# Projection with rotation: who normalises, who rotates the last pair, and when the values are stored

**Profile.** One profiled execution on the slowest core, in us unless ns is written; L12 is line 12 of the kernel. 1 busy time (PEld: TensorE's weight loads), 2 busy tenths in 40 slices (PEclk: granted clock), 3 DMA queues, 4 the chain that ended last, 5 costly groups with the idle time before them and its releaser, 6 DMA issues. The chain is left out here.

```text
span 2294.4 us, 45870 instructions
## 1 busy us (share of the span) xinstructions
PE 2084.8 (91%) x17861; PEld 1304.3 (57%) x17861; DVE 1627.3 (71%) x2087; ACT 1334.7 (58%) x2564; POOL 502.1 (22%) x553
## 2 busy tenths in 40 slices
PE   3998689999999999989959998739999999988998
PEld 3887533333333333368858887615555545547888
DVE  7776499999999999467764448947677777626333
ACT  3444248888888888814434453306667776662454
POOL 3000232211321321420021114762211212121110
PEclk9999869999999999989979999959999999999999
DMA  4003742243452632120030002693444555320000
GB/s 138 1 0 148 246 77 44 53 76 63 91 97 49 112 70 51 52 64 1 0 117 1 0 0 72 216 168 59 85 92 79 102 96 96 68 61 19 28 18 28
DMA packets 124667, 162.75 MB, mean 71 GB/s; under 512 B 54456, under 2 KB 77752, under 8 KB 124472
## 3 DMA queue, kind: packets, MB, share of 16 engines
q1 hardware_dynamic: 108168, 122.29, 24.9%
q0 software_dynamic: 15488, 36.22, 5.9%
q10 hardware_dynamic: 816, 1.57, 0.2%
HBM read 95.04 MB, written 63.70 MB: 69 GB/s over the span
## 5 line engine op out<-in xcount | busy, mean ns | idle before, releaser
L1463 DVE TENSOR_REDUCE att_maxes<-att_s_max 128x2 f32<-128x1024 f32 (+2 forms) x832 | 973.9, 1183 | 189.6 <-PE att_s_max L1284 88.8
L1442 ACT ACTIVATE att_probs<-att_s_exp 128x512 f32<-128x512 f32 (+3 forms) x1792 | 888.0, 552 | 242.9 <-PE att_s_exp L1341 117.6
L1365 PE MATMUL att_o_ps<-att_probs,att_v_st 128*32 128x256 f32 (+1 forms) x6912 | 526.2, 376 | 14.9 <-ACT att_o_sb L1421 14.2
L1341 PE MATMUL att_s_exp<-att_q_st,att_k_st 64*128 64x512 f32 (+3 forms) x1792 | 459.5, 474 | 4.8 <-ACT att_probs L1442 3.9
L1301 PE MATMUL att_s_max<-att_k_st,att_q_st 62*128 62x512 f32 (+3 forms) x1792 | 395.5, 418 | 69.3 <-POOL att_k_st L1511 33.3
L1341 PEld LDWEIGHTS att_s_exp<-att_q_st,att_k_st 64*128 64x128 f32 x1792 | 189.7, 184 | 343.6 <-ACT att_probs L1442 295.8
L1365 PEld LDWEIGHTS att_o_ps<-att_probs,att_v_st 128*32 128x32 f32 x6912 | 138.0, 108 | 256.7 <-issue 140.8
L1301 PEld LDWEIGHTS att_s_max<-att_k_st,att_q_st 62*128 62x128 f32 x1792 | 189.2, 194 | 92.7 <-issue 56.9
L1536 POOL TENSOR_TENSOR att_m_parts<-att_m_turned,att_zeros 32x128 fp32r<-32x128 f32 x64 | 28.9, 451 | 531.3 <-ACT att_m_turned L1408 390.1
L588 DVE TENSOR_TENSOR ffn1b_h_lo<-ffn1b_h,ffn1b_h_hi 128x512 fp32r<-128x512 f32 x64 | 45.1, 706 | 111.5 <-PE ffn1b_acc L135 100.2
L588 DVE TENSOR_TENSOR ffn1a_h_lo<-ffn1a_h,ffn1a_h_hi 128x512 fp32r<-128x512 f32 x64 | 45.6, 713 | 100.1 <-PE ffn1a_acc L135 71.5
(11 more groups left out here) (304 smaller groups left out, 3936.7 us busy)
## 6 DMA issues: line engine op xcount, KB each, us to landing
att_q_st<-q_parts SPq DMA_DIRECT2D x384, 64.0 KB, 5.3
att_k_st<-k_parts SPq DMA_DIRECT2D x192, 128.0 KB, 4.9
attention_rows<-att_o_sb POOLq DMA_DIRECT2D x64, 256.0 KB, 3.8
output_wide<-attention_weights POOLq DMA_DIRECT2D x36, 256.0 KB, 4.6
q_parts<-qkv_parts SPq DMA_DIRECT2D x16, 512.0 KB, 3.8
k_parts<-qkv_parts SPq DMA_DIRECT2D x16, 512.0 KB, 2.7
v_rows<-qkv_vt SPq DMA_DIRECT2D x16, 512.0 KB, 4.3
att_v_raw<-v_rows SPq DMA_DIRECT2D x32, 256.0 KB, 5.9
```

Of the source, the lines that this page charges most:

```text
L1341: mm = pe.matmul(s_exp[:, plan.bank[place], q0:512], k_st[rows, it.set, pr, kt * P:(kt + 1) * P], q_st[rows, it.set, qc, pr, q0:512], star ...
L1365: mm = pe.matmul(o_ps[j * VW:(j + 1) * VW, cols], v_st[:, it.par, kt, j, :], probs[:, step % 2, j, cols], start=kt == 0 and part == 0, sto ...
L1442: act.activation(probs[:, step % 2, j, q0:512], s_exp[:, plan.bank[place], q0:512], ACT.Exp, scale=1.0 if causal else 0.25).then_inc(s["ex ...
L1463: v.tensor_reduce(maxes[:, qc, :, pairs, qt - 4 * qc, kc], banks, AX.X, ALU.max).then_inc(s["max_done"], 1)
```

**Starting point.**

| what | before |
|---|---|
| median of 3 runs | 2297.52 us (2294.96 to 2304.47) |
| the profiled execution's own time | 2296.3 us |
| its span in the trace | 2294.4 us |
| mean granted TensorE clock | 0.958 |
| busy: PE / DVE / ACT / POOL | 2084.8 / 1627.3 / 1334.7 / 502.1 us |
| stage's first rotation on GpSimd | starts at 1400.69 us |
| last second part on GpSimd | ends at 1500.15 us |
| next stage's first GpSimd instruction | starts at 1508.66 us |

**Computes.**

```python
def _layernorm(x, axis=-1, eps=1e-05):
    m = jnp.mean(x, axis=axis, keepdims=True)
    v = jnp.var(x, axis=axis, keepdims=True)
    return (x - m) / jnp.sqrt(v + eps)
...
    def _L1_attn_ref(x, Wq, Wk, Wv, Wo, bo):
        B, N, D = (4, 512, 256)
        H = 16
        HD = D // H
        ...
        def _rope(t):
            d, n = (t.shape[-1], t.shape[-2])
            inv_freq = 1.0 / THETA ** (jnp.arange(0, d, 2, dtype=jnp.float32) / d)
            ang = jnp.arange(n, dtype=jnp.float32)[:, None] * inv_freq[None, :]
            cos = jnp.repeat(jnp.cos(ang), 2, axis=-1)
            sin = jnp.repeat(jnp.sin(ang), 2, axis=-1)
            x1, x2 = (t[..., ::2], t[..., 1::2])
            rot = jnp.stack([-x2, x1], axis=-1).reshape(t.shape)
            return t * cos + rot * sin
        b, n, _ = x.shape
        q = (x @ Wq.T).reshape(b, n, H, HD).transpose(0, 2, 1, 3)
        k = (x @ Wk.T).reshape(b, n, H, HD).transpose(0, 2, 1, 3)
        v = (x @ Wv.T).reshape(b, n, H, HD).transpose(0, 2, 1, 3)
        q = _rope(q)
        k = _rope(k)
        ...
    x = L0_attn_x            # (4, 1024, 256) float32
    x = x + 0.5 * _L0_ffn_ref(_layernorm(x, axis=-1), ...)
    x = x + _L0_attn_ref(_layernorm(x, axis=-1), ...)
    x = x + 0.5 * _L0_ffn_ref(_layernorm(x, axis=-1), ...)
    x = x + 0.5 * _L1_ffn_ref(_layernorm(x, axis=-1), ...)
    x = x + _L1_attn_ref(_layernorm(x, axis=-1), ...)
    x = x + 0.5 * _L1_ffn_ref(_layernorm(x, axis=-1), ...)
    return x
```

**Patch.** The normalisation of chunks 2 to 7 moves from VectorE, where one instruction subtracts the mean and multiplies, to ScalarE, where a tile takes two: the first adds the negated mean, the second, after a wait for the chunk's first ones, multiplies in place. ScalarE does this between the high parts of the next chunk and the first parts of this chunk's queries. VectorE normalises chunk 1 still, and makes the negated means ahead of it. The last pair (the keys of the last chunk) is rotated, and its second part made, on VectorE instead of GpSimd. SyncE stores the values of a chunk between its queries and its keys instead of after both.

```diff
--- before.py
+++ after.py
@@ -796,6 +796,7 @@
         turned_qk = sb("turned_qk", [P, 2, KD, CHUNK], F32)
         parts = sb("parts", [P, 2, QK, PARTS, CHUNK], F32R)
         vt = sb("vt", [P, 2, CT, D], F32)
+        neg_mean = sb("neg_mean", [P, TILES], F32)
         peaks = sb("peaks", [P, KINDS, CHUNKS], F32)
         peak = sb("peak", [P, KINDS], F32)
         peak_all = sb("peak_all", [1, KINDS], F32)
@@ -804,12 +805,29 @@
         qk_ps = ctx.enter_context(nc.psum_tensor(f"{name}_qk", [P, QK, CHUNK], F32))
         v_ps = ctx.enter_context(nc.psum_tensor(f"{name}_v", [P, CT, D], F32))
         s = semaphores(nc, E, name, "ln_step", "ln_var", "ln_std", "xn_ready", "turned", "hi_ready", "lo_ready",
-                       "qk_ready", "multiplied", "rotated", "measured", "p1_ready", "p2_ready", "v_ready", "vt_ready",
+                       "means", "centred", "qk_ready", "multiplied", "rotated", "measured", "p1_ready", "p2_ready", "rotated_last", "p2_last", "v_ready", "vt_ready",
                        "peak", "peak_turned", "peak_all", "peak_product")
         parts_out = [new_semaphore(nc, E, f"{name}_parts_out{i}") for i in range(2)]
         v_out = [new_semaphore(nc, E, f"{name}_v_out{i}") for i in range(2)]
         block = ctx.enter_context(nc.Block())
         PAIRS_IN_ALL = KINDS * CHUNKS
+
+        def rotate(eng, n, done):
+
+            if n >= 2:
+                eng.wait_ge(s["p1_ready"], n - 1)
+                eng.wait_ge(s["p2_ready"], n - 1)
+            eng.wait_ge(s["multiplied"], 2 * n + 2)
+            even, odd = turned_qk[:, n % 2, 0, :], turned_qk[:, n % 2, 1, :]
+            eng.tensor_tensor(even, with_cos[:, n % 2, 0, :], with_sin[:, n % 2, 1, :], ALU.subtract).then_inc(done, 1)
+            eng.tensor_tensor(odd, with_cos[:, n % 2, 1, :], with_sin[:, n % 2, 0, :], ALU.add).then_inc(done, 1)
+
+        def second_parts(eng, n, done):
+            c, kind = n // KINDS, n % KINDS
+            eng.wait_ge(s["p1_ready"], n + 1)
+            tiles = parts[:, c % 2, kind * KD:(kind + 1) * KD, :, :]
+            eng.tensor_tensor(tiles[:, :, 1, :], turned_qk[:, n % 2, :, :], tiles[:, :, 0, :].bitcast(F32),
+                              ALU.subtract).then_inc(done, 1)
 
         @block.tensor
         def _(pe):
@@ -845,11 +863,20 @@
         def _(act):
             norm_root(act, E, s["ln_var"], s["ln_std"], ALL)
 
+            def normalise_on_scalar(c):
+                tiles = range(c * CT, (c + 1) * CT)
+                for i in tiles:
+                    act.activation(E.xn[:, c % 2, i % CT, :], E.x[:, i, :], ACT.Identity, bias=neg_mean[:, i:i + 1]).then_inc(s["centred"], 1)
+                act.wait_ge(s["centred"], (c - 1) * CT)
+                for i in tiles:
+                    ins = act.activation(E.xn[:, c % 2, i % CT, :], E.xn[:, c % 2, i % CT, :], ACT.Copy, scale=E.rstd[:, i:i + 1])
+                ins.then_inc(s["xn_ready"], 1)
+
             def first_parts(n):
                 c, kind = n // KINDS, n % KINDS
                 if kind == 0 and c >= 2:
                     act.wait_ge(parts_out[c % 2], c // 2 * (16 * QK * PARTS))
-                act.wait_ge(s["rotated"], 2 * n + 2)
+                act.wait_ge(*((s["rotated_last"], 2) if n == PAIRS_IN_ALL - 1 else (s["rotated"], 2 * n + 2)))
                 act.activation(parts[:, c % 2, kind * KD:(kind + 1) * KD, 0, :], turned_qk[:, n % 2, :, :],
                                ACT.Copy).then_inc(s["p1_ready"], 1)
 
@@ -860,45 +887,33 @@
                     act.wait_ge(s["v_ready"], c * 2 + q + 1)
                     act.activation(vt[:, c % 2, 2 * q:2 * q + 2, :], v_ps[:, 2 * q:2 * q + 2, :], ACT.Copy).then_inc(s["vt_ready"], 1)
 
+            act.wait_ge(s["means"], 1)
             for c in range(CHUNKS):
                 if c:
                     first_parts(KINDS * c - 1)
                 if c < CHUNKS - 1:
                     part_hi(act, E, T, c + 1, 1 - c % 2, s)
+                if c < CHUNKS - 2:
+                    normalise_on_scalar(c + 2)
                 first_parts(KINDS * c)
                 store_v(c)
             first_parts(PAIRS_IN_ALL - 1)
 
         @block.gpsimd
         def _(p):
-            def rotate(n):
-
-                if n >= 2:
-                    p.wait_ge(s["p1_ready"], n - 1)
-                    p.wait_ge(s["p2_ready"], n - 1)
-                p.wait_ge(s["multiplied"], 2 * n + 2)
-                even, odd = turned_qk[:, n % 2, 0, :], turned_qk[:, n % 2, 1, :]
-                p.tensor_tensor(even, with_cos[:, n % 2, 0, :], with_sin[:, n % 2, 1, :], ALU.subtract).then_inc(s["rotated"], 1)
-                p.tensor_tensor(odd, with_cos[:, n % 2, 1, :], with_sin[:, n % 2, 0, :], ALU.add).then_inc(s["rotated"], 1)
-
-            def second_parts(n):
-                c, kind = n // KINDS, n % KINDS
-                p.wait_ge(s["p1_ready"], n + 1)
-                tiles = parts[:, c % 2, kind * KD:(kind + 1) * KD, :, :]
-                p.tensor_tensor(tiles[:, :, 1, :], turned_qk[:, n % 2, :, :], tiles[:, :, 0, :].bitcast(F32),
-                                ALU.subtract).then_inc(s["p2_ready"], 1)
-
-            for n in range(PAIRS_IN_ALL):
-                rotate(n)
+            for n in range(PAIRS_IN_ALL - 1):
+                rotate(p, n, s["rotated"])
                 if n:
-                    second_parts(n - 1)
-            second_parts(PAIRS_IN_ALL - 1)
+                    second_parts(p, n - 1, s["p2_ready"])
+            second_parts(p, PAIRS_IN_ALL - 2, s["p2_ready"])
 
         @block.vector
         def _(v):
             count_front(v, E, s)
             n = norm_variance(v, E, s["ln_step"], s["ln_var"], ALL)
             norm_rstd(v, E, s["ln_step"], s["ln_std"], ALL, n)
+            v.tensor_scalar(neg_mean[:, :], E.mean[:, :], -1.0, None, ALU.mult).then_inc(s["means"], 1)
+            normalise(v, E, 1, 1, s)
 
             def multiply(c, kind):
                 n = KINDS * c + kind
@@ -911,15 +926,11 @@
                     v.tensor_tensor(out[:, n % 2, :, :], tiles, angles, ALU.mult).then_inc(s["multiplied"], 1)
                 v.tensor_reduce(peaks[:, kind, c:c + 1], tiles, AX.XY, ALU.max, apply_absolute_value=True).then_inc(s["measured"], 1)
 
-            normalise(v, E, 1, 1, s)
             for c in range(CHUNKS):
                 multiply(c, 0)
                 if c < CHUNKS - 1:
                     part_lo(v, E, T, c + 1, 1 - c % 2, s)
                 multiply(c, 1)
-                if c < CHUNKS - 2:
-                    v.wait_ge(s["turned"], (c + 1) * KD)
-                    normalise(v, E, c + 2, c % 2, s)
             v.wait_ge(s["measured"], PAIRS_IN_ALL)
             v.tensor_reduce(peak[:, :], peaks[:, :, :], AX.X, ALU.max).then_inc(s["peak"], 1)
             v.wait_ge(s["peak_turned"], 1)
@@ -928,20 +939,23 @@
             v.tensor_tensor(peak_product[:, :], peak_all[:, 0:1], peak_all[:, 1:2], ALU.mult).then_inc(s["peak_product"], 1)
             v.wait_ge(s["peak_product"], 1)
             v.tensor_scalar(E.outweighed[:, :], peak_product[:, :], (MASK - UNDERFLOW) / (2 * HD), None, ALU.is_lt)
+            rotate(v, PAIRS_IN_ALL - 1, s["rotated_last"])
+            second_parts(v, PAIRS_IN_ALL - 1, s["p2_last"])
 
         @block.sync
         def _(sp):
             for c in range(CHUNKS):
                 par = c % 2
                 for kind, dram in enumerate((E.q_dram, E.k_dram)):
-                    sp.wait_ge(s["p2_ready"], KINDS * c + kind + 1)
+                    sp.wait_ge(*((s["p2_last"], 1) if KINDS * c + kind == PAIRS_IN_ALL - 1 else (s["p2_ready"], KINDS * c + kind + 1)))
                     for half in range(KD):
                         for part in range(PARTS):
                             rows = dram[part, :, c * CHUNK:(c + 1) * CHUNK].rearrange("(h two i) n -> two h i n", two=KD, i=HD // KD)
                             sp.dma_start(rows[half], parts[:, par, kind * KD + half, part, :].bitcast(F32)).then_inc(parts_out[par], 16)
-                sp.wait_ge(s["vt_ready"], c * 2 + 2)
-                sp.dma_start(E.v_dram[c * CHUNK:(c + 1) * CHUNK, :].rearrange("(t p) f -> p t f", p=P),
-                             vt[:, par, :, :]).then_inc(v_out[par], 16)
+                    if kind == 0:
+                        sp.wait_ge(s["vt_ready"], c * 2 + 2)
+                        sp.dma_start(E.v_dram[c * CHUNK:(c + 1) * CHUNK, :].rearrange("(t p) f -> p t f", p=P),
+                                     vt[:, par, :, :]).then_inc(v_out[par], 16)
             for par in range(2):
                 sp.wait_ge(parts_out[par], 16 * QK * PARTS * CHUNKS // 2)
                 sp.wait_ge(v_out[par], 16 * CHUNKS // 2)
```

**After the run.** Run time went down by 0.9%.

| what | before | after |
|---|---|---|
| median | 2298.21 us (2294.96 to 2304.47, 4 runs) | 2276.99 us (2276.21 to 2280.74, 4 runs) |
| profiled execution: time, span | 2296.3, 2294.4 us | 2276.35, 2274.3 us |
| stage's first rotation starts | 1400.69 us | 1398.98 us |
| last second part ends | 1500.15 us | 1480.14 us |
| next stage's first GpSimd instruction | 1508.66 us | 1487.77 us |

The ratio of after to before is 0.991, with a 95% interval of 0.9895 to 0.9924, so the change takes 0.8 to 1.05% off. (The median before stands at 2298.21 us here, as it was run once more beside the changed kernel.)

The account below looks back on a forecast made before the run. The prediction took VectorE to bound the stage, with GpSimd next. Its terms, 17.5 + 3.7 + 0.8 = 22.0 us, were cut to 21.5 for DMA, giving 2276 us, between 2270 and 2285.

Parts of the forecast that it names:

- the limit of the stage: Second layer's rotated projection: VectorE claimed as limit, busy 13.00 of 13.00 us, with GpSimd next at 9.97 us a chunk.
- the term of 17.5 us: Projection stage: GpSimd runs almost without gaps; about 18.5 us of removable waiting go, less about 1 us for an imperfect start.
- 1.16 us for one normalising instruction: VectorE in the projection stage: 24 of the 28 normalising instructions, at 1.16 us each, leave it.
- ScalarE, as forecast, had room: Projection stage: eight 128x256 passes a chunk at 0.35 us raise ScalarE from 4.2 to about 7 us, under 10.
- The other way out: Projection stage: ScalarE passes of 1.2 us need 13.8 us a chunk and set the pace; about 2300 us; no separate chance given.
- The last pair: Stage's end: 7.3 us in a row on GpSimd become about 3.6 us with the pair on VectorE, saving 3.7 us.
- The order of the stores: Stage's end: the last value store, issued at 1503.44 for 0.77 us, leaves the end, saving 0.8 us.
- 0.5 for the DMA: Whole sum: 22.0 us cut to 21.5, as DMA comes nearer its limit, a share of 0.83 instead of 0.64.

**Why the prediction was right, and where its steps missed.**

- **Main cause, as forecast: GpSimd stopped waiting for VectorE.** The prediction took VectorE for the limit of the stage and GpSimd, at 9.97 us a chunk, for the next one (10.07 measured), and put 17.5 us on GpSimd's waits for VectorE. GpSimd's waits for VectorE's products fell from 73.6 to 56.2 us, by 17.4; its pairs now begin every 5.04 us. With only the normalisation moved to ScalarE the kernel took 2281.81 us beside 2297.05 of the kernel before (ratio 0.9928, 0.9911 to 0.9944), and the stage 82.66 us instead of 99.46. That part carries 16.8 of the 18.3 us that the stage lost, so the term of 17.5 us was 0.7 too large.
- **What the prediction did not see: why VectorE was the limit.** It read a full VectorE as work, at 1.16 us for one normalising instruction (the mean of all 28; the 24 made while GpSimd works average 1.29). But 0.41 of that is the instruction. The rest is standing still while GpSimd runs an instruction of its own: four in a row take 1.38 us beside an idle GpSimd and 4.98 beside a working one, and of these the first three each end 0.15 us after GpSimd's do. When the same instruction, still on VectorE and at the same place, read PSUM instead of SBUF (other rows, so without the right normalisation), four took 1.89 us, the stage 82.86 us and the kernel 2282.97 us (ratio 0.9927, 0.9907 to 0.9948). So the cause of the gain is that the normalisation no longer collides with GpSimd; that it left VectorE is only how the change gets there. The number came out right because the prediction took GpSimd's waits, and not VectorE's busy time, as the term of the sum; both mechanisms take the same waits away.
- The Trainium skill, page "SBUF — State Buffer", section "Who interferes with whom", states this rule. VectorE and GpSimd share one pair of ports to SBUF, and whichever of the two starts first keeps it for its whole instruction; on VectorE's side it concerns instructions with two SBUF inputs and `tensor_scalar` in a two-port mode. The traces agree in what stood still: the normalising `tensor_scalar` (up to 2.48 us instead of 0.41) and the rotation with two SBUF inputs (2.75 instead of 0.69) did, and the form that reads PSUM (0.53 us each time) did not. No run shows in which mode the `tensor_scalar` ran.
- **ScalarE, as forecast, had room.** The prediction estimated 0.35 us for a pass of 128x256, and about 7 us a chunk. Four passes took 1.70 us, 0.43 each, so 3.4 us for a chunk's eight, and ScalarE was busy for 6.2 to 7.2 of 10 us. The other way out that the prediction named, passes of 1.2 us that make ScalarE the limit, did not come.
- **The last pair was mis-sized: 3.7 us forecast, 1.4 measured.** From the end of pair 13's second part to the end of the last one it took 7.2 us before and 5.8 after, where the forecast was from 7.3 to 3.6. The prediction let VectorE rotate in 0.65 + 0.65 us while GpSimd still made the second part of pair 14. The first rotation took 2.75 us, for it stood still until GpSimd was done (at 1476.64; it ended at 1477.18). Held back until GpSimd was idle, in one execution, it took 0.69 us, and the last second part ended only 0.25 us later. So 2.1 of the 2.2 us that are missing were standing still, and moving the pair saved a part of what it was meant to overlap. With the last pair and the store order changed alone, the kernel took 2295.78 us beside 2297.05 (ratio 0.9999, 0.9986 to 1.0012), the stage 98.04 us instead of 99.46.
- **The order of the stores: 0.8 us forecast, 0.2 to 0.9 measured.** The time from the last second part to the next stage was 8.51 us before, 7.63 after, 8.28 with the last pair and the store order changed alone and 8.34 when the last rotation was held back. With the old order it was 8.70 and 8.68 in the two kernels that changed only the normalisation, so some of this is scatter. The values' store leaves the end, but now it sits between the queries' and the keys' stores: the keys were ready at 1480.14 and issued at 1480.64, and issuing them took 3.74 us instead of 2.98.
- **The sum.** Forecast 17.5 + 3.7 + 0.8, less 0.5 for the DMA: 21.5 us. In the trace the stage gives 18.3 and the time behind it 0.9, 19.2 together. For the 0.5 no run has a price: the DMA share rose from 0.64 to 0.81 or 0.82, near the 0.83 forecast, but what that costs was not measured. The rest of the way to the spans' 20.1 us lies outside the stage: it began 1.7 us sooner, and what follows it took 0.8 us longer. Over the six kernels the first rotation began between 1398.98 and 1402.68 us although all that differs ahead of it is one VectorE instruction of 0.18 us, and the kernels that have it are both the earliest and the latest; so that part is scatter between executions. The medians differ by 21.2 us, but the forecast's 21.5 came so near by luck: its terms were 2.3 us more than the stage and the stores gave.

**What to carry to other kernels.**

A VectorE that is busy for the whole of a stage may be waiting inside its instructions. Compare an instruction with the same one where GpSimd is idle (here 1.29 against 0.41 us on average) before its time is taken for work. If GpSimd paces a stage, put beside it on VectorE what reads PSUM, and move to ScalarE what reads SBUF as the normalisation does here; and do not count on an overlap of two instructions that both want SBUF on these two engines (the first rotation instruction of the last pair cost 2.75 us, not 0.69).

**What the runs showed of the hardware.**

- A VectorE instruction that stands still for GpSimd is recorded as busy from its first try. The normalising instruction ranged from 0.40 to 2.48 us within one stage. A product of two single numbers, both in SBUF, took 1.42 us before and 0.27 after. It began 0.93 us into a GpSimd second part before, and 0.27 us ahead of the end of a GpSimd rotation after, and both times it ended 0.01 us after GpSimd's instruction; how long it takes with nothing in its way no run shows. Here are the two rows, of the kernel before and after:

```profile
L928 DVE TENSOR_TENSOR qkv_peak_product<-qkv_peak_all x1: 1420/1420/1420, 1491.5 to 1491.5; 1x1 f32<-1x1 f32 x1
```

```profile
L939 DVE TENSOR_TENSOR qkv_peak_product<-qkv_peak_all x1: 273/273/273, 1471.8 to 1471.8; 1x1 f32<-1x1 f32 x1
```

- Not every VectorE instruction stands still. A `tensor_scalar` on one single number right behind that product took 0.14 us in the changed kernel, inside a GpSimd second part. The products with cosines and sines, which read one input from PSUM and one from SBUF, took 1.21 to 1.23 us all 32 times before the change.
- GpSimd lost next to nothing in these collisions: the first rotation instruction of a pair took 1283 ns and the second part 2402 ns on average before the change, 1291 and 2400 after it. Only the second rotation instruction was a little longer where it followed on a stalled VectorE instruction: about 1.34 us instead of 1.31 or less. In each of the 18 cases GpSimd's instruction had started first, by 0.11 us or more.
- From PSUM the 128x256 instruction took 0.53 us, from SBUF 0.41 alone and 1.29 on average beside GpSimd, so the source that is slower by itself was the faster one here.
